# A graph network's nodes pass: third product scaled by ScalarE, and another cyclic order of four engines

### Which function is being tuned?

```python
h = jnp.maximum(_layernorm(x, axis=-1), 0.0)
x = x + _L0_gnn_ref(h, edge_weight, src, dst)                       # h @ W_mask
h = jnp.maximum(_layernorm(x, axis=-1), 0.0)
x = x + _L1_gnn_ref(h, edge_index, edge_weight, W, b, W1, b1, W2, b2)
   # gather-sum over edges with degree norms; relu(h7 @ W1 + b1) @ W2 + b2
h = jnp.maximum(_layernorm(x, axis=-1), 0.0)
x = x + _L2_gnn_ref(h, edge_index, W, b)                            # gather-sum, @ W + b, leaky relu
h = jnp.maximum(_layernorm(x, axis=-1), 0.0)
x = x + _L3_gnn_ref(h, edge_index, W0, b0, g0, beta0, W1, b1, g1, beta1)
   # twice: (x + agg / deg) @ W.T + b, layernorm, * g + beta, silu
```

### What does the change do?

`scale_product` moves from VectorE to ScalarE (an activation with Copy and a scale per row in place of a tensor_scalar), and in the nodes pass each of the four engines goes through its steps in another order with other lags. In the order of one period, with the lag in brackets:

| engine | before | after |
|---|---|---|
| TensorE | product 2 (3), hidden (1), product 3 (4), head (1), turn 2 (2), turn 1 (0), turn 3 (3) | turn 3 (4), turn 1 (0), head (1), turn 2 (2), product 3 (4), hidden (0), product 2 (2) |
| ScalarE | copy turn 1 (1), squares of product 2 (3), relu 1 (0), copy hidden (1), relu 2 (2), silu (6), squares of pre (5), copy turn 2 (2), copy with silu (3) | scale product 2 (4), relu 1 (0), copy hidden (1), squares of pre (5), relu 2 (2), squares of product 2 (3), copy with silu (4), silu (6), copy turn 1 (0), copy turn 2 (2) |
| VectorE | add gathered 1 (1), beta (7), add gathered 2 (3), add out (7), scale product 2 (4), second state (2), measure 1 (0), measure 2 (2), gain (6), add last (5), add skip (0) | second state (3), add out (8), measure 2 (3), gain (7), add last (6), add gathered 1 (1), add skip (1), add gathered 2 (3), beta (7), measure 1 (0) |
| GpSimd | gathers 0 and 1 (0), root of pre (6), scale and shift 1 (0), scale and shift 2 (2), root of product 2 (3) | scale and shift 1 (2), gather 1 (1), scale and shift 2 (4), root of pre (7), root of product 2 (5), gather 0 (0) |

```diff
--- before.py
+++ after.py
@@ -991,24 +991,24 @@
 
                 if type(i) is int and i == 0 and q == 0:
                     pool.wait_ge(sums_copied.sem, sums_copied.all("edges4"))
+                p = pair(i, q, 2)
+                if p is not None:
+                    scale_and_shift(1, p)
+                p = pair(i, q, 1)
+                if p is not None:
+                    gather_tile(p, 1)
+                p = pair(i, q, 4)
+                if p is not None:
+                    scale_and_shift(2, p)
+                p = pair(i, q, 7)
+                if p is not None:
+                    power_of_squares(p, summed_l, sum_l, eps_added_l, var_eps_l, rstd_ready_l, rstd_l)
+                p = pair(i, q, 5)
+                if p is not None:
+                    power_of_squares(p, summed3, sum3, eps_added3, var3, rstd_ready3, rstd3)
                 p = pair(i, q, 0)
                 if p is not None:
                     gather_tile(p, 0)
-                p = pair(i, q, 0)
-                if p is not None:
-                    gather_tile(p, 1)
-                p = pair(i, q, 6)
-                if p is not None:
-                    power_of_squares(p, summed_l, sum_l, eps_added_l, var_eps_l, rstd_ready_l, rstd_l)
-                p = pair(i, q, 0)
-                if p is not None:
-                    scale_and_shift(1, p)
-                p = pair(i, q, 2)
-                if p is not None:
-                    scale_and_shift(2, p)
-                p = pair(i, q, 3)
-                if p is not None:
-                    power_of_squares(p, summed3, sum3, eps_added3, var3, rstd_ready3, rstd3)
 
             for q in range(NPAIR):
                 pool_period(0, q)
@@ -1288,6 +1288,15 @@
                                                 ACT.Square, scale=1.0 / 16, accum_out=sum3[:, g:g + 1])
                 done.then_inc(summed3.sem, 1)
 
+            def scale_product(p):
+
+                act.wait_ge(*of_pair(rstd_ready3, p))
+                for t in range(2):
+                    g = 2 * p[2] + t
+                    done = nc.scalar.activation(left[:, g, :], product_bank[2][:, t * D:t * D + D],
+                                                ACT.Copy, scale=rstd3[:, g:g + 1])
+                done.then_inc(scaled.sem, 1)
+
             def squares_of_pre(p):
 
                 i, back, place = p
@@ -1307,33 +1316,36 @@
 
             def act_period(i, q):
 
-                p = pair(i, q, 1)
-                if p is not None:
-                    copy_turned(1, p)
-                p = pair(i, q, 3)
-                if p is not None:
-                    squares_of_product(p)
+                p = pair(i, q, 4)
+                if p is not None:
+                    scale_product(p)
                 p = pair(i, q, 0)
                 if p is not None:
                     relu_of_norm(1, p)
                 p = pair(i, q, 1)
                 if p is not None:
                     copy_hidden(p)
-                p = pair(i, q, 2)
-                if p is not None:
-                    relu_of_norm(2, p)
-                p = pair(i, q, 6)
-                if p is not None:
-                    silu(p)
                 p = pair(i, q, 5)
                 if p is not None:
                     squares_of_pre(p)
                 p = pair(i, q, 2)
                 if p is not None:
+                    relu_of_norm(2, p)
+                p = pair(i, q, 3)
+                if p is not None:
+                    squares_of_product(p)
+                p = pair(i, q, 4)
+                if p is not None:
+                    copy_silu(p)
+                p = pair(i, q, 6)
+                if p is not None:
+                    silu(p)
+                p = pair(i, q, 0)
+                if p is not None:
+                    copy_turned(1, p)
+                p = pair(i, q, 2)
+                if p is not None:
                     copy_turned(2, p)
-                p = pair(i, q, 3)
-                if p is not None:
-                    copy_silu(p)
 
             for ph, period in zip(EDGE_PASSES, (edges1_period, edges2_period, edges3_period, edges4_period)):
                 if ph == "edges2":
@@ -1728,27 +1740,27 @@
 
             def pe_period(i, q):
 
-                p = pair(i, q, 3)
-                if p is not None:
-                    multiply_pair(2, p, W_av0, scaled, 1)
-                p = pair(i, q, 1)
-                if p is not None:
-                    multiply_to_hidden(p)
                 p = pair(i, q, 4)
                 if p is not None:
-                    multiply_pair(3, p, W_av1, pre_ready, 2)
+                    turn(3, p)
+                p = pair(i, q, 0)
+                if p is not None:
+                    turn(1, p)
                 p = pair(i, q, 1)
                 if p is not None:
                     multiply_by_head(p)
                 p = pair(i, q, 2)
                 if p is not None:
                     turn(2, p)
+                p = pair(i, q, 4)
+                if p is not None:
+                    multiply_pair(3, p, W_av1, pre_ready, 2)
                 p = pair(i, q, 0)
                 if p is not None:
-                    turn(1, p)
-                p = pair(i, q, 3)
-                if p is not None:
-                    turn(3, p)
+                    multiply_to_hidden(p)
+                p = pair(i, q, 2)
+                if p is not None:
+                    multiply_pair(2, p, W_av0, scaled, 1)
 
             for q in range(NPAIR):
                 pe_period(0, q)
@@ -2398,15 +2410,6 @@
                 v.tensor_tensor(pair_of(resid, p), in_bank(1), pair_of(skip, p),
                                 ALU.add).then_inc(second_made.sem, 1)
 
-            def scale_product(p):
-
-                dve.wait_ge(*of_pair(rstd_ready3, p))
-                for t in range(2):
-                    g = 2 * p[2] + t
-                    last = v.tensor_scalar(left[:, g, :], product_bank[2][:, t * D:t * D + D],
-                                           rstd3[:, g:g + 1], None, ALU.mult)
-                last.then_inc(scaled.sem, 1)
-
             def add_last(p):
 
                 i, back, place = p
@@ -2444,56 +2447,51 @@
                     copy_half(1, i)
                 if q == NPAIR - 1 and (type(i) is not int or i < NGROUPS - 1):
                     copy_half(0, i + 1)
+                p = pair(i, q, 3)
+                if p is not None:
+                    second_state(p)
+                p = pair(i, q, 8)
+                if p is not None:
+                    add_out(p)
+                p = pair(i, q, 3)
+                if p is not None:
+                    measure_state(2, p)
+                    aggregate_state(2, p)
+                p = pair(i, q, 7)
+                if p is not None:
+                    gain(p)
+                p = pair(i, q, 6)
+                if p is not None:
+                    add_last(p)
                 p = pair(i, q, 1)
                 if p is not None:
                     add_gathered(1, p)
-                p = pair(i, q, 7)
-                if p is not None:
-                    add_beta(p)
+                p = pair(i, q, 1)
+                if p is not None:
+                    add_skip(p)
                 p = pair(i, q, 3)
                 if p is not None:
                     add_gathered(2, p)
                 p = pair(i, q, 7)
                 if p is not None:
-                    add_out(p)
-                p = pair(i, q, 4)
-                if p is not None:
-                    scale_product(p)
-                p = pair(i, q, 2)
-                if p is not None:
-                    second_state(p)
+                    add_beta(p)
                 p = pair(i, q, 0)
                 if p is not None:
                     measure_state(1, p)
-                p = pair(i, q, 0)
-                if p is not None:
                     aggregate_state(1, p)
-                p = pair(i, q, 2)
-                if p is not None:
-                    measure_state(2, p)
-                p = pair(i, q, 2)
-                if p is not None:
-                    aggregate_state(2, p)
-                p = pair(i, q, 6)
-                if p is not None:
-                    gain(p)
-                p = pair(i, q, 5)
-                if p is not None:
-                    add_last(p)
-                p = pair(i, q, 0)
-                if p is not None:
-                    add_skip(p)
 
             dve.wait_ge(sums_copied.sem, sums_copied.all("edges4"))
             copy_half(0, 0)
-            for q in range(NPAIR):
-                dve_period(0, q)
-            with dve.Fori(1, NGROUPS - 1) as i:
+            for i in (0, 1):
+                for q in range(NPAIR):
+                    dve_period(i, q)
+            with dve.Fori(2, NGROUPS - 1) as i:
                 for q in range(NPAIR):
                     dve_period(i, q)
             for i in (NGROUPS - 1, NGROUPS):
```

(9 more changed lines are left out.)

### Where does the old version spend its time?

One profiled execution on the slowest core, in us unless ns is written; L12 is line 12 of the kernel. 1 busy time (PEld: TensorE's weight loads), 2 busy tenths in 40 slices (PEclk: granted clock), 3 DMA queues, 4 the chain that ended last, 5 costly groups with the idle time before them and its releaser, 6 DMA issues.

```text
span 3948.9 us, 74665 instructions
## 1 busy us (share of the span) xinstructions
PE 3482.7 (88%) x18571; PEld 2800.9 (71%) x18571; DVE 2870.9 (73%) x8719; ACT 2464.7 (62%) x5983; POOL 2542.4 (64%) x4055
## 2 busy tenths in 40 slices
PE   7995899996689976679969999999999999999998
PEld 6774677774478863358857777777878777777876
DVE  8998676765656656645548777877878787878887
ACT  6774566663456644434447777777777776777776
POOL 3443777876744437645547777777777777777775
PEclk9997999996689985589989999999999999999999
DMA  8200666666645548844434444454444544444442
GB/s 336 95 0 22 197 207 206 209 198 189 225 149 184 191 158 238 243 124 138 127 136 156 170 157 165 160 175 150 160 175 146 172 153 165 163 173 154 166 166 101
DMA packets 246996, 651.66 MB, mean 165 GB/s; under 512 B 48511, under 2 KB 113847, under 8 KB 230552
## 3 DMA queue, kind: packets, MB, share of 16 engines
q1 hardware_dynamic: 161880, 392.03, 28.3%
q0 software_dynamic: 85056, 258.98, 22.0%
HBM read 403.94 MB, written 246.96 MB: 165 GB/s over the span
## 4 chain that ended last, share of the span: by engine, by line
DMA 21%; issue 20%; PE 19%; POOL 17%; DVE 16%; ACT 3%; DVEq 1%; POOLq 1%; SPq 0%; ACTq 0%
DMA got<-table,node_now 13%; DMA got<-table,idx_now 5%; PE bank L1555 4%; PE bank L1698 4%; POOL left L785 3%; POOL got L953 3%; POOL rstd L968 3%; PE bank L1368 2%; DVE left L2406 2%; DVE W_mask L1863 2%; POOL rec_sorted L795 2%; PE bank L1518 1%; PE bank L1531 1%; PE bank L1686 1%; POOL shift L976 1%
## 5 line engine op out<-in xcount | busy, mean ns | idle before, releaser
L1698 PE MATMUL bank<-W_av,turned 128*128 128x256 f32 x3136 | 819.8, 391 | 2.1 <-DVE pre L2417 1.6
L1698 PEld LDWEIGHTS bank<-W_av,turned 128*128 128x128 f32 x3136 | 560.5, 195 | 121.2 <-issue 12.5
L953 POOL DMA_INDIRECT got<-table,node_now x392 | 467.3, 1192 | 114.6 <-issue 112.1
L854 POOL DMA_INDIRECT got<-table,idx_now x294 | 325.5, 1107 | 158.6 <-issue 74.0
L1686 PE MATMUL bank<-ident,left 128*128 128x128 f32 x2352 | 319.1, 282 | 104.5 <-DVE left L2385 79.7
L1725 PE MATMUL bank<-W_head,hidden 128*128 128x256 f32 x1568 | 393.1, 380 | 4.4 <-ACT hidden L1267 4.4
L1469 PE MATMUL bank<-W_mask,rows 128*128 128x256 f32 x1568 | 380.3, 386 | 0.0
L1686 PEld LDWEIGHTS bank<-ident,left 128*128 128x128 f32 x2352 | 267.1, 144 | 158.6 <-DVE left L2385 80.0
L1712 PE MATMUL bank<-turned,W_gcn 128*128 128x256 f32 x1568 | 372.9, 381 | 1.4 <-ACT turned L1248 1.4
L1248 ACT ACTIVATE turned<-bank 128x512 f32<-128x512 f32 x392 | 232.7, 594 | 150.6 <-PE bank L1686 150.3
L1712 PEld LDWEIGHTS bank<-turned,W_gcn 128*128 128x128 f32 x1568 | 283.7, 191 | 55.7 <-ACT turned L1248 2.0
(11 more groups left out here) (259 smaller groups left out, 8765.0 us busy)
## 6 DMA issues: line engine op xcount, KB each, us to landing
got<-in_x SPq DMA_DIRECT2D x196, 256.0 KB, 2.9
table<-skip SPq DMA_DIRECT2D x7, 5376.0 KB, 38.3
out<-got SPq DMA_DIRECT2D x28, 1024.0 KB
table<-got SPq DMA_DIRECT2D x28, 1024.0 KB, 5.5
rows<-out SPq DMA_DIRECT2D x28, 1024.0 KB, 6.4
out<-pre SPq DMA_DIRECT2D x28, 1024.0 KB
out<-got SPq DMA_DIRECT2D x28, 768.0 KB
table<-got SPq DMA_DIRECT2D x28, 768.0 KB, 4.1
```

What stands on the lines that cost most here:

```text
L854: nc.gpsimd.indirect_dma_start(rows[:, g, :] if ph == "edges1" else got_e[:, g, :], None, out if ph == "edges1" else cells, bass.IndirectO ...
L953: nc.gpsimd.indirect_dma_start(got[:, g, :], None, table, bass.IndirectOffsetOnAxis(ap=node_now[:, g, N_LAST:N_LAST + 1].bitcast(I32), axi ...
L1698: last = pe.matmul(o, turned[:, 2 * place + t, c * P:(c + 1) * P], weight[:, c, :], start=(c == 0), stop=(c == 1 and bias is None))
```

### What were the times without the change?

| what | value |
|---|---|
| time, median of 3 runs | 3948.72 us |
| the profiled execution's own time | 3950.71 us |
| its span | 3948.9 us |
| busy: PE / DVE / ACT / POOL | 3482.7 / 2870.9 / 2464.7 / 2542.4 us |
| mean granted clock of TensorE | 0.924 |
| DMA, mean | 165 GB/s |
| chain that ended last, largest shares | DMA 21%, issue 20%, PE 19%, POOL 17%, DVE 16% |

### What was expected?

TensorE was taken to bound the nodes pass; with fewer stalls a 9.2 us period gives 3949 - 196 x 0.56 + 10 = 3849, say 3845 us. Range 3805 to 3920 us, 8 times in 10; faster 0.85, slower 0.10.

### What happened to the run time?

New time over old: 1.0348, so slower.

| | time, median | ratio to before, 95% interval |
|---|---|---|
| before | 3949.93 us | |
| after | 4085.48 us (4084.3 to 4092.54) | 1.0348 (1.0331 to 1.0366) |

The changed kernel is 3.5% slower, about 135 us. The span of the profiled execution is 4082.6 us.

What follows compares the result with a forecast made beforehand.

Steps and rivals of the forecast that it cites:

- TensorE sets the pace: Nodes pass: TensorE, busy 382.73 of 400 us, sets the 9.76 us period; up to 0.79 us of it is stall and aftermath.
- The waits for gathered rows would go: VectorE at add_skip: with the second gather issued about a period ahead, most of the 126.9 us waited per 1000 us should go.
- The scaling would cost ScalarE at most 1.19 us a pair: Scaling leaves VectorE (0.95 us a pair); ScalarE goes from 7.0 to about 8.2 of 9 us, still under TensorE.
- With a period of 9.2 us: Nodes pass: the period expected after the change, 0.56 us shorter for each of 196 pairs.
- the sum: Forecast time of the whole kernel: 3949 - 196 x 0.56 + 10 = 3849, say 3845 us.
- The way to the slower side: Ring through ScalarE, TensorE and VectorE, about 8.4 us; stretched to 10 us it gives about 4005 us; slower had chance 0.10.
- The 10 us that the longer lags were to add at the ends: Ends of the nodes pass: longer lags add perhaps one period, 10 us, to the time.

### Why was the prediction wrong?

The main cause: the new orders of ScalarE and GpSimd close a ring between these two engines. ScalarE does the second relu and then the squares of the third product; GpSimd waits for these squares (0.99 us a period), takes their root, and has two gathers and both scale-and-shift steps to do before it can release the next second relu. Once round takes 10.42 us on the mean of 1000 us (9.76 us a pair before), over 196 pairs 129 of the measured 135 us. Exchanging only the squares and the second relu on ScalarE brought the kernel from 4085 to 3926 us, and issuing one gather ahead of the root on GpSimd to 3905 us, both faster than the kernel before (ratios 0.9922 and 0.9864).

Point by point:

- TensorE sets the pace before the change, with up to 0.79 us of a period of 9.76 us lost to stalls. As a bound this was not contradicted: the best run, with the gather ahead of the root, got 0.33 us of it back (period 9.43 us, 106 pairs in 1000 us), with TensorE busy 391.92 of 400 us.
- The waits for gathered rows would go. They did: VectorE's wait where it adds them to the skip path fell from 126.9 to 0.0 us per 1000 us.
- The scaling would cost ScalarE at most 1.19 us a pair and leave it under TensorE. It held: two scalings span 0.86 us, and ScalarE is busy 7.5 us a period (287.75 / 400 x 10.42), not 8.2. With the scaling alone moved the kernel took 3938 us, ratio 0.9976 (0.9966 to 0.9986); with the scaling put back on VectorE in the new orders it took 4113 us. The move isn't the cause.
- "With a period of 9.2 us": this is the step that failed. It took for granted that, once the gather was in time, TensorE alone would set the period. GpSimd was in no term of the sum, and with it the period came out at 10.42 us. GpSimd had been busy 298 of 400 us, which looked like room, but its steps wait on one another across engines in a fixed order, and this order decides whether its idle time can be used: in the changed kernel 9.43 us of each period are its own steps and the gaps between them, and its one wait for the squares makes up the rest.
- The size of 9.2 us failed by itself too. With the gather ahead of the root, TensorE alone was busy 391.92 / 400 x 9.43 = 9.24 us of each period. With the measured period of 9.43 us the same sum gives 3949 - 196 x 0.33 + 10 = 3894 us, and that run took 3905 us, not 3845.
- The way to the slower side, with 1 chance in 10, named a ring too, but another: from ScalarE through TensorE and VectorE, 8.4 us if undisturbed and 10 us with longer handovers. The ring that closed has no step of TensorE or VectorE in it, and its time, 4085 us, lay beyond the 4005 us named for that side.
- What the sum also lacked is that VectorE's order decides how long GpSimd's steps are. GpSimd's busy time rose from 7.3 to 8.1 us a pair for the same instructions. With the addition of beta cut to two columns, the step of GpSimd beside it fell from 0.65 to 0.19 us and the kernel from 4085 to 3993 us. With the same addition kept whole and only moved one place ahead in VectorE's order, another step of GpSimd grew by 0.45 us a period and the kernel took 4067 us.

The two parts, GpSimd's wait for the squares and its stretched steps, don't add up to separate shares of the 135 us: each is a piece of the same ring, and taking either away shortens it until another limit is reached. What binds next once the wait is gone wasn't isolated; in the two faster runs GpSimd waits 31 and 45 us per 1000 us for VectorE's moments, and TensorE is busy 98% and 96% of the time, so both are nearly full. The 10 us that the longer lags were to add at the ends weren't isolated either.

### What carries over to other kernels?

Before reordering engines that work in a cycle, follow every ring of waits through each in-order engine, the lightly loaded ones too, and add up one turn: a period can't be shorter than the longest turn (divided by the periods that the turn spans; here one), however idle the engines look. Where a ring is too long, look for two neighbouring steps on one engine of which the later one releases another engine and doesn't need the earlier one, and exchange them; here this was worth 159 us on ScalarE. Or, ahead of a step that waits, put one of the same engine that waits for nothing; here this was worth 181 us on GpSimd. Put GpSimd's small steps beside passes of VectorE that read PSUM or a single operand, and VectorE's additions of two SBUF operands beside steps off the ring.

### What did the runs show of the hardware?

A GpSimd addition or product on 128x2 values took 0.20 us alone and 0.64 to 0.72 us where it began with a VectorE addition of two 128x512 operands in SBUF; it ended within 0.06 us of the addition's end. Beside an addition with one operand in PSUM, in the run with the gather ahead of the root, such a step kept its 0.20 us (start, duration, engine, line; VectorE's and GpSimd's own timelines, 3000 to 3011 us):

```profile
3001.43 0.68 DVE L2420 TENSOR_TENSOR pre<-bank,got 128x512 f32<-128x512 f32 x1
```

```profile
3001.76 0.21 POOL L963 TENSOR_TENSOR var_eps<-moments,eps_w 128x2 f32<-128x2 f32 x1
3001.91 0.20 POOL L965 TENSOR_TENSOR shift<-moments,minus_one 128x2 f32<-128x2 f32 x1
```

Beside a pass of VectorE over a single operand it wasn't stretched either (timeline of the changed kernel, all engines):

```profile
3013.24 0.74 DVE L2382 BATCH_NORM_STATS2 stats<-resid 128x6 f32<-128x256 f32 x2
3013.34 0.18 POOL L965 TENSOR_TENSOR shift<-moments,minus_one 128x2 f32<-128x2 f32 x1
```

The Trainium skill, page "SBUF — State Buffer", section "Who interferes with whom", says that a VectorE instruction with two SBUF inputs contends with a GpSimd instruction that reads SBUF, and one with at most one SBUF input outside the two-port modes does not. The trace agrees with both halves: 0.65 us beside two SBUF operands, 0.20 us beside a PSUM and an SBUF operand, 0.18 us beside one SBUF operand.

TensorE's granted clock was 1.00, the upper level of 2.4 GHz, with TensorE busy 361.31 of 400 us in the changed kernel, and 0.98 on the mean with 382.73 of 400 us before. The lower clock doesn't go with the higher load: with the gather ahead of the root TensorE was busy 391.92 of 400 us at 1.00. Longer single waits stood ahead of a fall. In the kernel before, the transposes waited 2.02 us up to 3005.64 and 0.48 us up to 3007.22; from 3009 to 3011 us the clock was 0.50, the lower level of 1.2 GHz, and a group of four matmuls took 1.73 us from 3009.67 and 1.03 us from 3014.04. In the changed kernel the transposes wait about 1 us in each period (0.99 us up to 3010.09), and of the 20 stretches of 20 us from 2500 to 2900 us all show 1.00 but one: 0.91 from 2580 to 2600, where they waited 2.94 us. What makes the clock fall was tested by no run.
